# One slot between the start of an inversion and its first product

## The edit

From step 5 on (the first whose next step is of the fourth block), the slot in which an inversion's reciprocals stand holds none of its products any more: these begin one slot later, and so does all that is counted from them.

```diff
             else:
                 at = max(at, known_at(ss))
                 begin_at[at] = ss
+                at += 1
                 quota = 3 if block_of(ss + 1) > 3 else 4
             left = NOPS
             while left:
```

## The program it belongs to

```python
probs = softmax(logits + causal_mask)               # 16 heads of 8 channels
L = eye(s) - tril(probs, -1)
rhs = diagonal(probs)[..., None] * v
A = solve_triangular(L, rhs, lower=True)            # the part that the change is about
x = x + ga * (A @ Wd.T + bd)
h = layernorm(x) * (1 + cb) + sb
sx, ix = top_k(sim[0], 8); sy, iy = top_k(sim[1], 8)     # product keys, 4 heads
w = silu(h . down[indices]) * softmax(scores)
x = x + gb * (silu(h @ Wg.T) * (h @ Wu.T) @ Wd2.T + w . up[indices])
```

## Baseline

| | before |
|---|---|
| median of 3 runs (lowest, highest) | 1965.62 us (1962.29, 1968.4) |
| the profiled execution, its span | 1966.87 us, 1965.1 us |
| busy share: TensorE, VectorE, ScalarE, GpSimd | 76%, 78%, 29%, 4% |
| chain that ended last: VectorE, TensorE | 46%, 40% |
| granted TensorE clock, mean | 0.778 |
| solve steps of the attention, from the first reciprocals to the last link | 180 to 1270 us |

### Profiler output for the unedited kernel

How to read it: one execution, slowest core, us unless ns; L and a number is a source line. 1 busy time by engine, 2 the same in 40 slices (tenths; PEclk the granted TensorE clock), 3 DMA queues, 4 the chain that set the end, 5 groups by cost and what they waited for, 6 DMA issues and landing times.

```text
span 1965.1 us, 50053 instructions
## 1 busy us (share of the span) xinstructions
PE 1492.7 (76%) x21984; PEld 997.5 (51%) x21984; DVE 1541.4 (78%) x3723; ACT 571.5 (29%) x810; POOL 85.3 (4%) x89
## 2 busy tenths in 40 slices
PE   6665378887867768888987875678888787878876
PEld 4343255554545445544544543446556464646546
DVE  4983678888787697789788555688898989898896
ACT  2001122322433243334444452232231313232230
POOL 1000000000000000000000000000000000000000
PEclk8776666666887686677677685789898898989898
DMA  8469532220232022032021122000000000000000
GB/s 194 97 150 175 104 64 63 64 64 10 64 63 56 17 56 56 15 59 56 11 55 39 18 56 87 2 1 7 1 7 2 6 2 6 2 6 7 2 6 7
DMA packets 131421, 86.14 MB, mean 44 GB/s; under 512 B 100738, under 2 KB 118276, under 8 KB 126724
## 3 DMA queue, kind: packets, MB, share of 16 engines
q1 hardware_dynamic: 131204, 82.95, 19.3%
HBM read 31.54 MB, written 49.28 MB: 41 GB/s over the span
## 4 chain that ended last, share of the span: by engine, by line
DVE 46%; PE 40%; issue 5%; ACT 5%; POOL 1%; DMA 1%; SPq 1%; DVEq 0%; POOLq 0%; ACTq 0%
DVE mraw L1249 12%; DVE tb L1290 7%; DVE zb L1295 6%; PE pb L1013 5%; PE pb L928 4%; PE pb L908 3%; PE pb L938 3%; DVE iv L1357 3%; PE pb L1027 3%; PE pb L1038 3%; DVE sv L1350 3%; PE pb L871 2%; DVE r L1433 2%; PE pb L854 2%; DVE su L1444 2%
## 5 line engine op out<-in xcount | busy, mean ns | idle before, releaser
L1249 DVE TENSOR_REDUCE mraw<-pb 128x2 f32<-128x1024 f32 (+3 forms) x304 | 350.4, 1163 | 70.6 <-PE pb L859 53.1
L629 ACT ACTIVATE et<-pb 128x1024 f32<-128x1024 f32 x224 | 229.5, 1024 | 235.5 <-PE pb L871 234.8
L1290 DVE TENSOR_TENSOR tb<-cst,zb 128x31 f32<-128x31 f32 (+15 forms) x496 | 178.2, 359 | 71.7 <-POOL cst L554 59.2
L854 PE MATMUL pb<-kall,qa 64*128 64x512 bf16 (+3 forms) x768 | 148.5, 425 | 73.0 <-DVE mraw L1249 67.2
L908 PE MATMUL pb<-et,a_all 128*9 128x128 f32 x3584 | 179.9, 331 | 2.0 <-issue 1.1
L1295 DVE TENSOR_TENSOR zb<-zb,tb 128x31 f32<-128x31 f32 (+15 forms) x496 | 169.0, 341 | 13.4
L1027 PE MATMUL pb<-r,hoty 128*128 128x64 bf16 x3072 | 122.9, 207 | 72.3 <-DVE r L1433 58.6
L871 PE MATMUL pb<-qm,kall 64*128 64x128 bf16 x2304 | 140.6, 255 | 29.8 <-ACT et L629 13.2
L1027 PEld LDWEIGHTS pb<-r,hoty 128*128 128x128 bf16 x3072 | 117.0, 107 | 83.5 <-DVE r L1433 60.7
L1013 PE MATMUL pb<-h2T,down_s 128*128 128x512 f32 x256 | 132.0, 669 | 33.8 <-ACT su L704 33.8
L871 PEld LDWEIGHTS pb<-qm,kall 64*128 64x128 bf16 x2304 | 83.8, 109 | 93.3 <-issue 35.6
(11 more groups left out here) (190 smaller groups left out, 2178.9 us busy)
## 6 DMA issues: line engine op xcount, KB each, us to landing
ed_d<-ed SPq DMA_DIRECT2D x32, 1024.0 KB, 4.5
cst<-ed_d SPq DMA_DIRECT2D x128, 64.0 KB, 4.8
qs_d<-qkp SPq DMA_DIRECT2D x48, 128.0 KB, 2.4
ks_d<-qkp SPq DMA_DIRECT2D x48, 128.0 KB, 2.4
qa<-qs_d SPq DMA_DIRECT2D x64, 96.0 KB, 2.6
kall<-ks_d SPq DMA_DIRECT2D x8, 672.0 KB, 21.6
xin<-L_attn_hidden_states SPq DMA_DIRECT2D x4, 512.0 KB, 9.2
kall<-onesk SPq DMA_DIRECT2D x2, 1024.0 KB, 18.6
```

Source lines behind the costliest of these rows:

```text
L629: nc.scalar.activation(dst, src, ACT.Exp, scale=SCALE).then_inc(s["exp_done"], 1)
L854: last = mm(place, qa[64 * hh:64 * hh + HALF, par, bb, g0 + m, :], kall[64 * hh:64 * hh + HALF, batch(s_, bb), g0 + m, c0:c0 + w], start=m ...
L1249: V.reduce_max(mraw[:, bb, :, g0:g0 + count, c0 // 512], unit_bank(k)[:, :].rearrange("p (e n) -> p e n", e=2)[:, :, 0:count * w].rearrang ...
L1290: V.tensor_tensor(tb[:, 0:u, 0:w], xb[:, par, j:j + 1, u:].broadcast_to([P, u, w]), zb[:, par, 0:u, j:j + 1].broadcast_to([P, u, w]), ALU. ...
```

## Measured

The edit cost 0.71% of the run time.

| | before | after |
|---|---|---|
| median (lowest, highest), 5 runs each | 1964.85 us (1962.29, 1968.4) | 1978.3 us (1974.83, 1985.15) |
| ratio, 95% interval | | 1.0071, 1.0042 to 1.0101 |
| span of the profiled execution | 1965.1 us | 1975.7 us |
| mean granted TensorE clock | 0.778 | 0.78 |

The change made the kernel slower by 0.71%, 13.9 us (8.3 to 19.8 us by the interval).

What follows compares the result with a forecast made beforehand. Where the change acts, VectorE and TensorE were taken to hold each other up through maxima and PSUM buffers. 18 us gained less 8 us lost gave 10 us, so 1955.5 us, 8 times in 10 between 1940 and 1971 us.

Steps and rivals of the forecast that it cites:

- VectorE's wait for GpSimd would go, worth 18 us: When an inversion begins: maxima put over GpSimd's 2.34 us product remove most of VectorE's 2.8 us wait, 18 us gained.
- Ten more links are pressed into their latest slot, worth 8 us: In the solve, pair steps 6 to 9: each added link leaves TensorE idle about 0.8 us, so 8 us lost.
- Every inversion would end one slot later: In the changed steps each inversion ends a slot later, pressing the solve against its latest slot in steps 6 to 9.
- Nothing else would cost: Beyond the 8 us for pressed links no loss was counted; the tail and the expert part don't change.
- The way it could end slower: VectorE, held 2.6 us for each of ten links, can't catch up: 26 us against 18 us, near 1974 us; slower 0.20.

## Afterwards

### Why the prediction was wrong

The prediction was 1955.5 us, faster by 10 us, with 1940 to 1971 us as its range. Measured were 1978.3 us, slower by 13.9 us. The main cause of the outcome: the extra slot delays the end of every inversion, and with it the seven links of the solve. With only those links moved to where the change puts them, and all else as before, the kernel took 1990.38 us, 26.7 us more; with the products set apart as the change does but no link moved, it took 1947.59 us, 17.9 us less. The change does both, and the loss is larger: 26.7 less 17.9 is 8.8 us, within the change's own interval of 8.3 to 19.8 us though below its 13.9 us.

- **VectorE's wait for GpSimd would go, worth 18 us: right, within what was measured.** Setting apart without delay gained 17.9 us (12.6 to 23.4 us), with two fuller slots in each inversion to hold its end. Seen from the other side, the kernel with all of the delay and nothing set apart (1992.43 us) is 13 us slower than the changed one. The count under it was less good: the trace of before has this wait in ten changed inversions, not eight (the waits were read from 540 us on), and in the changed kernel five of them keep 1.4 to 2.8 us, 8.5 us in all.
- **Ten more links are pressed into their latest slot, worth 8 us: right in kind, too small.** The count of pressed links was read rightly from the schedule, and with the links of those four steps (6 to 9) alone delayed the kernel lost 12.8 us (7.9 to 17.9 us), 1.3 us for each of the ten instead of 0.8 us; some of it may be their lateness and not the pressing. The 0.8 us was TensorE's own idle time between two links, and this was about met: with those links late it waited 9.9 us more between links. Left out was what comes through VectorE: held in program order at the rows, it takes no maximum until the links are through (15.1 us without one in the changed kernel's slot with all seven links of step 8, 11.05 us before), and TensorE waited 12.4 us more for maxima to free its buffers.
- **Every inversion would end one slot later: too little.** Where one inversion follows the other without a gap the delays add up, and steps 5 to 14 end 1, 1, 2, 3, 4, 4, 2, 1, 1 and 1 slots later.
- **Nothing else would cost: wrong, and this is the step that failed.** The sum gave a price only to pressed links, and put those that are merely later at nothing, without a reason. Links that were merely later, by one to four slots, in step 5 and in steps 10 to 14, got none, and they cost 5.1 us (0.8 to 9.2 us) and 7.9 us (2.6 to 13.0 us) when delayed alone. These 13 us and the 4.8 us missed on the pressed ones are 17.8 us; the forecast and the result lie 23.9 us apart as differences to before (10 us faster, 13.9 us slower), and most of the rest is the 5.1 us between the 8.8 us of the two parts and the 13.9 us of the change, which is within the intervals.
- **The way it could end slower** was put at 1974 us, with 26 us for the delay against 18 us gained. The total of the delay (26.7 us measured) was met, but by luck: it charged all of it to the ten pressed links, at 2.6 us each, and they carry half.

What stays open is why merely later links cost. With the links of steps 10 to 14 late VectorE waits 7.9 us more for logits. With those of step 5 late, the three slots from the last of them on ran at a granted clock of 0.50 in all four traces, and at 0.77 to 0.81 in the four with these links in place, where they hold one link less. No run separates the place from the clock.

The clock took part in single stretches. Three slots with links of step 5 took 8.35 us in the kernel before, with TensorE at a granted clock of 1.00 (2.4 GHz), and 12.62 us at 0.50 (1.2 GHz) in the kernel with the products set apart and no link late, with TensorE recorded busy for all of the 12.62 us. The Trainium skill, in "TensorE: Matmul & The Clock Gate", Part 1, says of the clock that "activity releases the throttle"; that trace doesn't bear this out for recorded busy time alone, as the clock stayed low through 12.62 us of it. In the changed kernel it stayed at 0.50 through 23.26 us of it, from 958.58 us on. Over the whole span the profiles show the same mean clock before and after, 0.778 and 0.78, so the mean clock isn't what separates these two executions. That it has no part in the 13.9 us isn't shown: the kernel before ran at 0.777 to 0.788 in eight further runs, the changed one at 0.778 to 0.781 and the one with all links late at 0.774 to 0.779.

### What to carry to other kernels

When a wait is hidden by moving work one slot later, price all that is counted from that slot, not only what hits a limit, and look whether the shift adds up from one piece of work to the next (here to four slots). Gain and delay can be measured apart by moving the dependents alone. If the same wait can be hidden with the end held in place, as here by giving two slots one operation more each (1947.59 us), the gain stays. In a chain handed between two engines that also feed each other in program order, the idle time of the engine between two links is only part of a link's price: with the links of four steps late, 9.9 us more of it came with 12.4 us more of waiting for maxima.

### What was not expected

- The delay of the links, which depend on the inversions, cost more (26.7 us) than setting the products apart gained (17.9 us), though every engine had idle time of 20% or more.
- TensorE ran 12.62 us without recorded idle time at a granted clock of 0.50, and the same three slots took 8.35 us at 1.00.
- Wherever the seven links of step 5 stood one slot later, TensorE ran the three slots from the last of them on at a granted clock of 0.50, in four traces of four.
